# Expert tiles loaded as rows and turned by TensorE instead of by a transposing DMA, with a ring of sixteen result buffers and a re-ordered tail

## The diff under test

- A tile's rows are loaded as they lie (`XW`, four buffers). TensorE turns them with four 128 x 128 transposes into PSUM bank 3, and ScalarE copies all four at once into `XTf`. The turns run two tiles ahead, and from tile 50 on up to eight.
- `Y` and `XS` have sixteen places. Rows are loaded after the turn of tile t-4, and `XS` after the result of tile t-10 and the put of tile t-16.
- The loop in the middle is written out; TensorE's load of the next expert number moves from behind `back` into `front`.
- At the start of the tiles, TensorE does other products before the first `front`.
- In the last tiles, the sums of earlier results are placed between the product and the low half.
- The subtraction of the identity from `adjN` moves from GpSimd to VectorE.
- The last block's results are loaded by ScalarE's queue, its sums are ordered in pairs, and it is stored in two halves.

```diff
+RING = 2 * UNROLL
+NW = 4
+NS = 10
+LEAD = 2
+MORE = range(50, 62, 2)
...
+        XW = sb("XW", [P, NW, 2, D], U32)
...
-        Y = xu[:].rearrange("p (r a d) -> p r a d", r=NY, a=2)
+        Y2 = [w[:].rearrange("p (r a d) -> p r a d", r=NY, a=2) for w in (xu, ylast)]
...
+        psX = ps[:, 3, 0:SLOT].bitcast(F16).rearrange("p (h s) -> p h s", h=2)
+
+        def turns_after(t):
+            first, end = (min(a + LEAD + sum(n <= a for n in MORE) + 1, NTILES) for a in (t - 1, t))
+            return range(first, end)
...
             def step(t, u):
...
                     front(t + 2, (u + 2) % UNROLL)
-                back(t, u)
...
+                if t >= FIRST_SUM:
+                    sums(t - FIRST_SUM)
+                if t < FIRST_SUM:
+                    back(t, u)
+                if t + 2 < NTILES:
                     late(t + 2, (u + 2) % UNROLL)
...
+                if t >= FIRST_SUM:
+                    back(t, u)
+                    sums_end(t - FIRST_SUM)
...
         def _(sp):
...
-                    if t >= UNROLL:
-                        sp.wait_ge(s("h_done2"), t - UNROLL + 1)
-                    sp.dma_start_transpose(XTf[:, u], slots.bitcast(F16)[bass.ds(r, SLOT), 0:2 * D]).then_inc(s(f"xt{u}"), 16)
-                    if t >= UNROLL:
-                        sp.wait_ge(s(f"put{u % NY}"), 32 * ((t - UNROLL) // NY + 1))
-                    sp.dma_start(XS[:, u], slots[bass.ds(r, SLOT), D:].rearrange("(a p) w -> p a w", a=2)).then_inc(s(f"xs{u}"), 16)
+                    if t >= NW:
+                        sp.wait_ge(s("turned"), t - NW + 1)
+                    sp.dma_start(XW[:, t % NW], slots[bass.ds(r, SLOT), 0:D].rearrange("(a p) w -> p a w", a=2)).then_inc(s(f"xw{t % NW}"), 16)
+                    if t >= NS:
+                        sp.wait_ge(s("y_ready"), t - NS + 1)
+                    if t >= RING:
+                        sp.wait_ge(s(f"put{t % RING}"), 32 * (t // RING))
+                    sp.dma_start(XS[:, t % RING], slots[bass.ds(r, SLOT), D:].rearrange("(a p) w -> p a w", a=2)).then_inc(s(f"xs{t % NS}"), 16)
...
         def _(pool):
...
-            for k in range(NC):
-                blk = adjN[:, k, k * P:(k + 1) * P]
-                ins = nc.gpsimd.tensor_tensor(blk, blk, ident32, ALU.subtract)
-            ins.then_inc(s("n_full"), 1)
...
         def _(act):
...
+            def x_copy(t):
+                act.wait_ge(s("turned"), t + 1)
+                if t >= UNROLL:
+                    act.wait_ge(s("h_done2"), t - UNROLL + 1)
+                copy(XTf[:, t % UNROLL], psX).then_inc(s("xt_copied"), 1)
+
             def silu(t, u):
...
+                for n in turns_after(t):
+                    x_copy(n)
...
+            results(act, NTILES)
+            load_y(act, NB * NC // OB - 1)
...
         def _(dve):
...
+            for k in range(NC):
+                blk = adjN[:, k, k * P:(k + 1) * P]
+                ins = v.tensor_tensor(blk, blk, ident32, ALU.subtract)
+            ins.then_inc(s("n_full"), 1)
...
-                    dve.wait_ge(s("h_hi"), wide_count(t))
-                    v.tensor_tensor(Hh[:, q, 1], product(u), Hh[:, q, 0], ALU.subtract).then_inc(s("h_parts"), 1)
+
+            def hidden_lo(t, u):
+
+                dve.wait_ge(s("h_hi"), wide_count(t))
+                v.tensor_tensor(Hh[:, u % 2, 1], product(u), Hh[:, u % 2, 0], ALU.subtract).then_inc(s("h_parts"), 1)
...
+            def sums_end(n):
+                bank = sum_bank(n)
                 dve.wait_ge(s("paired"), n + 1)
                 v.tensor_tensor(x_rows_of(n), bank, x_rows_of(n), ALU.add).then_inc(s("combined"), 1)
...
         def _(pe):
...
+            def turn(t):
+
+                pe.wait_ge(s(f"xw{t % NW}"), 16 * (t // NW + 1))
+                if t == 0:
+                    pe.wait_ge(s("z_split"), NC * NB)
+                else:
+                    pe.wait_ge(s("xt_copied"), t)
...
+                for h in range(2):
+                    for a in range(2):
+                        ins = nc.tensor.transpose(psX[:, h, a * P:(a + 1) * P], XW[:, t % NW, a].bitcast(F16)[:, h * D:(h + 1) * D], ident16)
+                ins.then_inc(s("turned"), 1)
+
             def front(t, u):
...
-                pe.wait_ge(s(f"xt{u}"), landed(t, u))
+                pe.wait_ge(s("xt_copied"), t + 1)
...
                     ins.then_inc(s(f"h_done{c}"), 1)
+                    if c == 0 and 2 <= t + 1 < NTILES:
+                        early(t + 1, (u + 1) % UNROLL)
+                for n in turns_after(t):
+                    turn(n)
...
-            front(0, 0)
             s2(NG - 1, False, (0,))
             prefix(NG - 2)
+            turn(0)
             s2(NG - 1, False, (1,))
-            tiles_loop(pe, early, front, back, between)
+            turn(1)
+            front(0, 0)
+            tiles_loop(pe, lambda t, u: None, front, back, between)
```

More of the change, by code:

```diff
@@ L64 @@
 WIDE = 2 * UNROLL
-LOOP = 5 * UNROLL
+RING = 2 * UNROLL
[3 more added lines that the diff above has]
+MORE = range(50, 62, 2)
 FIRST_SUM = 62
@@ L162, in end, with __init__ @@
         assert self.n == self.per, (self.n, self.per)
+class TableSteps(Steps):
+    def __init__(self, eng, sem, first, per):
+        super().__init__(eng, sem, 0, per)
+        self.base = first
 def gnn_moe_kernel(nc, x, adj, adj_t, alpha, w_t, d, fc_w, fc_b, router_t, w1_t, w3_t, w2_t, c32, c16, pad, out):
@@ L297, in carve @@
             return a.rearrange(pattern, **k)
-        XS = carve(UNROLL * 2 * 2 * REST, U32, "p (r a w) -> p r a w", r=UNROLL, a=2)
+        XS = carve(RING * 2 * 2 * REST, U32, "p (r a w) -> p r a w", r=RING, a=2)
         XSf = XS.bitcast(F32)
@@ L304, in gnn_moe_kernel, with Y @@
         Hh = carve(2 * 2 * HC * SLOT, F16, "p (r h c s) -> p r h c s", r=2, h=2, c=HC)
-        Y = xu[:].rearrange("p (r a d) -> p r a d", r=NY, a=2)
+        Y2 = [w[:].rearrange("p (r a d) -> p r a d", r=NY, a=2) for w in (xu, ylast)]
+        def Y(t):
+            return Y2[t // NY % 2][:, t % NY]
         sums_old = 2 * (NB * NC // OB) * (NG - 2) // NG
@@ L330, in table_bank @@
         def table_bank(part):
-            return psR[0:1, TAB:512] if part == 0 else ps[0:1, 3, :]
+            return psR[0:1, TAB:512] if part == 0 else ps[0:1, 3, SLOT:512]
+        psX = ps[:, 3, 0:SLOT].bitcast(F16).rearrange("p (h s) -> p h s", h=2)
+        def turns_after(t):
+            first, end = (min(a + LEAD + sum(n <= a for n in MORE) + 1, NTILES) for a in (t - 1, t))
+            return range(first, end)
         S = {}
@@ L354, in gnn_moe_kernel, with tiles_loop @@
         out_rows = out[0:TOKENS, :].rearrange("(t p) d -> p t d", p=P)
[L356 to L364, removed]
+        def tiles_loop(eng, early, front, back, between, late=lambda t, u: None, sums=lambda n: None, sums_end=lambda n: None):
             for t in range(WIDE):
@@ L381, in step @@
             def step(t, u):
-                if not isinstance(t, int) or t + 2 < NTILES:
+                if t + 2 < NTILES:
                     front(t + 2, (u + 2) % UNROLL)
-                back(t, u)
-                if not isinstance(t, int) or t + 2 < NTILES:
+                if t >= FIRST_SUM:
+                    sums(t - FIRST_SUM)
+                if t < FIRST_SUM:
+                    back(t, u)
+                if t + 2 < NTILES:
                     late(t + 2, (u + 2) % UNROLL)
-                if not isinstance(t, int) or t + 3 < NTILES:
+                if t >= FIRST_SUM:
+                    back(t, u)
+                    sums_end(t - FIRST_SUM)
+                if t + 3 < NTILES:
                     early(t + 3, (u + 3) % UNROLL)
-            end = OLD // UNROLL * UNROLL
-            for t in range(WIDE, LOOP):
+            for t in range(WIDE, NTILES):
                 between(t)
                 step(t, t % UNROLL)
[L394 to L400, removed]
         def narrow(t):
@@ L416, in wide_count, with load_y, results @@
             return t - (WIDE - 1)
+        def load_y(eng, b):
+            eng.dma_start(yin[b], ybuf[b * YB:(b + 1) * YB, :].rearrange("(p i k) d -> p i k d", i=OB, k=2)).then_inc(s(f"y_in{b}"), 16)
+        def results(eng, tiles):
+            for n in range(RING):
+                eng.wait_ge(s(f"put{n}"), 32 * ((tiles + RING - 1 - n) // RING))
         block = ctx.enter_context(nc.Block())
@@ L486, in _ @@
             old_blocks = blocks * (NG - 2) // NG
[L488 to L493, removed]
             def store(b):
@@ L497, in store, with store_half @@
                 sp.dma_start(out_rows[:, b * OB:(b + 1) * OB, :], X[:, b * OB:(b + 1) * OB, :]).then_inc(s("out_st"), 16)
+            def store_half(n):
+                sp.wait_ge(s("combined"), n + 1)
+                rows = slice(n * OB // 2, (n + 1) * OB // 2)
+                sp.dma_start(out_rows[:, rows, :], X[:, rows, :]).then_inc(s("out_st"), 16)
             load_tiles(STARTS[2], OLD + UNROLL)
-            results(OLD)
+            results(sp, OLD)
```

(130 more changed lines are left out.)

## The program it belongs to

```python
# graph layer, on layernorm(x)
h = einsum('bnd,ed->bne', xn, fc_in_w) + fc_in_b
for 8 steps:
    f = sigmoid(alpha) * 0.5 * (adj @ h - h) + h @ w_eff - h + xn
    h = h + f / 8
x = x + h
# experts, on layernorm(x)
probs = softmax(xn @ router_w.T);  top 2 of 8, renormalised -> gates
h = silu(xn @ w1[e].T) * (xn @ w3[e].T)      # 128 -> 341, each expert
y = h @ w2[e].T                              # 341 -> 128
x = x + sum_e gates[e] * y[e]
```

## Baseline

| | before |
|---|---|
| time, median of 3 | 616.86 us |
| profiled execution: its own time, its span | 618.42 us, 616.6 us |
| TensorE matmul busy | 549.7 us (89%) |
| VectorE busy | 415.7 us (67%) |
| ScalarE busy | 349.1 us (57%) |
| GpSimd busy | 319.4 us (52%) |
| TensorE in the chain that ended last | 52% |

### One profiled run, no edit

How to read it: one execution, slowest core, us unless ns; L and a number is a source line. 1 busy time by engine, 2 the same in 40 slices (tenths; PEclk the granted TensorE clock), 3 DMA queues, 4 the chain that set the end, 5 groups by cost and what they waited for, 6 DMA issues and landing times.

```text
span 616.6 us, 15503 instructions
## 1 busy us (share of the span) xinstructions
PE 549.7 (89%) x5061; PEld 408.4 (66%) x5062; DVE 415.7 (67%) x1297; ACT 349.1 (57%) x765; POOL 319.4 (52%) x364
## 2 busy tenths in 40 slices
PE   5699999898999999999998988999999599999840
PEld 2355575665757676575766977888888488888730
DVE  4696456877767777686785866866666265656775
ACT  2434238556384655547454499766676276667650
POOL 3201002275484747648471687777777365666440
PEclk9799999999999999999998999999999699999975
DMA  6452000411010101101012433455344444439949
GB/s 212 137 194 89 5 1 1 159 35 37 20 42 29 33 29 36 39 24 43 28 43 50 86 76 81 94 106 92 90 91 119 95 91 99 88 85 264 298 158 272
DMA packets 88129, 55.03 MB, mean 89 GB/s; under 512 B 63925, under 2 KB 80821, under 8 KB 86634
## 3 DMA queue, kind: packets, MB, share of 16 engines
q1 hardware_dynamic: 79418, 35.80, 24.2%
q0 software_dynamic: 8640, 18.30, 10.2%
HBM read 22.28 MB, written 24.58 MB: 76 GB/s over the span
## 4 chain that ended last, share of the span: by engine, by line
PE 52%; DVE 13%; POOL 12%; ACT 8%; issue 5%; DMA 5%; SPq 3%; POOLq 0%; DVEq 0%; ACTq 0%
PE ps L1493 12%; PE ps L1494 12%; PE ps L1495 12%; POOL slots L548 6%; PE ps L1743 5%; PE ps L1745 5%; PE ps L1744 5%; POOL ybuf L604 2%; ACT B L629 2%; POOL rstd L569 2%; DVE B L1450 2%; DVE ps L1447 2%; ACT xr L690 2%; DMA alfc<-in_alpha 1%; DMA ylast<-ybuf 1%
## 5 line engine op out<-in xcount | busy, mean ns | idle before, releaser
L548 POOL DMA_INDIRECT slots<-pay,idx x128 | 129.7, 1013 | 97.4 <-DVE idx L1145 63.3
L604 POOL DMA_INDIRECT ybuf<-xu,B x142 | 137.3, 967 | 76.4 <-ACT xu L827 44.2
L1743 PE MATMUL ps<-B,W 128*128 128x256 f16 x426 | 117.9, 277 | 23.2 <-DMA B<-slots 10.7
L1745 PE MATMUL ps<-B,W 128*128 128x256 f16 x426 | 117.6, 276 | 0.0
L1744 PE MATMUL ps<-B,W 128*128 128x256 f16 x426 | 117.5, 276 | 0.0
L1450 DVE TENSOR_TENSOR B<-ps,B 128x768 f16<-128x768 f32 x55 | 52.6, 957 | 48.5 <-ACT B L629 42.4
L1493 PE MATMUL ps<-W,B 128*128 x426 | 78.0, 221 | 3.5 <-ACT xu L827 3.5
L1494 PE MATMUL ps<-W,B 128*128 x426 | 77.9, 222 | 0.0
L1495 PE MATMUL ps<-W,B 128*128 x426 | 77.7, 221 | 0.0
L1447 DVE SCALAR_TENSOR_TENSOR ps<-ps,stage 128x768 f32<-128x768 f32 x55 | 53.0, 964 | 25.0 <-ACT stage L813 23.6
L629 ACT ACTIVATE B<-ps 128x768 f16<-128x768 f32 (+1 forms) x63 | 49.4, 783 | 31.1 <-DVE ps L1447 15.6
(11 more groups left out here) (258 smaller groups left out, 1394.8 us busy)
## 6 DMA issues: line engine op xcount, KB each, us to landing
X<-in_x SPq DMA_DIRECT2D x8, 512.0 KB, 4.0
out_rows<-X SPq DMA_DIRECT2D x8, 512.0 KB
stage<-in_w_t SPq DMA_DIRECT2D x2, 1364.0 KB
ybuf<-xu,B POOLq DMA_INDIRECT x142
slots<-pay,idx POOLq DMA_INDIRECT x128, 2.4
B<-slots SPq DMA_TRANSPOSE x71
B<-slots SPq DMA_DIRECT2D x71, 9.0 KB
slots<-in_pad SPq DMA_DIRECT2D x8, 137.0 KB
```

The source lines that it names most:

```text
L548: nc.gpsimd.indirect_dma_start(out=slots, out_offset=bass.IndirectOffsetOnAxis(ap=places[:, k, tt:tt + 1], axis=0), in_=rows[:, tt, :], in ...
L604: nc.gpsimd.indirect_dma_start(out=ybuf, out_offset=bass.IndirectOffsetOnAxis(ap=XS[:, u, a, 0:1], axis=0), in_=Y[:, u % NY, a, :], in_off ...
L1743: mm(o, hi, XTf[:, u, 0], start=True, stop=False)
L1745: ins = mm(o, lo, XTf[:, u, 0], start=False, stop=True)
```

## Expected

The prediction took TensorE to bound the expert tiles and summed 616.9 + 15.8 + 3 - 10 - 4 - 2.6 - 4 - 1 - 7 to about 607 us, between 597 and 618.

## Timing with the edit

The kernel now needs 6.0% more time.

The changed kernel takes 654.12 us (median of 4, 653.74 to 656.34) against 617.2 us before. The ratio is 1.060, with a 95% interval of 1.058 to 1.063. The time was expected to fall, and it rose by 37 us. The profiled execution has a span of 652.1 us against 616.6 us.

A forecast was written before the change was run, and what follows sets the result against it.

The forecast's parts named there:

- the frame: Whole kernel: TensorE is the bound in the expert tiles, so the change costs its added TensorE work and pays at TensorE's stops.
- the new order of the last tiles: Last eight tiles: VectorE's sums of 0.62 and 0.69 us lengthen each step; one then fills a gap, saving 4 us.
- The named way to the slower side: Every tile: ScalarE's copy between silu and high half delays the chain 0.3 us, adding 21 us, near 628; slower 0.13.
- The stop near 480 us: 7.9 us stop from SyncE's loads hanging on puts eight tiles back; sixteen places free it, saving 10 us with slow products.
- Transposes 15.8: TensorE, all 71 tiles: four added transposes per tile at 0.22 us a tile cost 15.8 us.
- copies in narrow tiles 3: ScalarE in narrow tiles: little room for the added copy of 512 float16 per tile, estimated at 0.6 us; 3 us allowed.
- the load of the next expert number -7: TensorE's tile steps: moving this load into `front` hides some of the weight load's idle time for issue, saving 7 us.
- the 30.1 us before the change: Weight load's idle time for issue in front of the tiles' first products, about 0.4 us a tile, partly to be hidden.
- The first tile's load: Start of the tiles: the load, 2.83 us on the chain, hides behind other products, saving 4 us with slow products.
- The start: Kernel start: GpSimd's 3.42 us become under 1 us on VectorE, saving 2.6 us.
- The final load and store: End of the kernel: the final load and store give a saving of 1 us.

## Review

### Why the prediction was wrong

Main cause: the early turns of the last tiles (TensorE's transposes of their rows) met loads that could not come early. From tile 50 on the turns run up to eight tiles ahead of the products, so that TensorE reaches the turn of tile 64 in the step of tile 56. SyncE issues that tile's load only after the put of tile 55 has landed, and each later row load stands behind a load that waits for the result of ten tiles back, and behind a 1 MB read. Ten tiles back is no slack here: `back` runs two tiles behind `front`, so the turn of tile 69 stands ahead of `back` of tile 59, while its rows stand behind a load that waits for the result of tile 58. From that result to that turn took 6.6 us (579.85 to 586.44 us), where a step without early turns takes 3.2 us. With turns two tiles ahead to the end the time was 616.35 us instead of 654.12 us: the whole loss and slightly more. With the early turns kept, the row loads of the last tiles issued ahead of the put and the reads, and none of them held to a result of ten tiles back, it was 624.74 us. So 29.4 us are the order and the waits of SyncE's queue taken together, and 8.4 us are left between those two kernels. The early turns cost more than 8.4 us by themselves: at tile 62's result the kernel that has them is 13.7 us behind, with 7.5 us of waits for ScalarE's copy between two turns of one step, and it gets 5.5 us back after the last result, since its sums are done sooner.

The step that failed is the frame: that "the change therefore costs what it adds to TensorE and pays where TensorE stands still". It summed the work added and the old stops removed, and gave no term to new stops. A turn is 0.22 us of work, but it is also a new wait in TensorE's order: TensorE stood 24.1 us at the turns for rows. The kernel and its diff showed the numbers, a lead of up to eight tiles and loads held to the result of ten tiles back and the put of tile 55, and the prediction did not set them against each other. It counted the new order of the last tiles as a gain of 4 us only.

The named way to the slower side was ScalarE's copy in the chain of every tile, 21 us. It did not happen. The copy takes 0.59 us and ScalarE's room sufficed in the wide tiles: with turns two tiles ahead TensorE is busy for 50.00 us from 500 to 550 us, and the tiles from 40 to 60 take 64.6 us against 64.0 us before.

Term by term, in the kernel with turns two tiles ahead to the end (616.35 us) unless another is named:

- The stop near 480 us, forecast at 10 us: between the results of tiles 37 and 38 that kernel gains 10.2 us. With only the wait for the put of eight tiles back restored, the stop came back and cost 11.6 us. Mechanism and size were right.
- Transposes 15.8, copies in narrow tiles 3, the load of the next expert number -7, net +11.8 us: measured from the result of tile 0 to that of tile 37, +7.1 us, and from tile 38 to 62, +1.3 us. The net was near, one part was not. Put back behind `back` alone, that load costs 0.9 us in all and not 7 (2.1 us between the results of tiles 38 and 70, nothing before), and with it back the idle time for issue before the weight load is 10.2 us: the 30.1 us before the change were not its price. In the wide tiles the transposes do take their 0.22 us, but the gap between `back` and the next `front` shrank by as much, from 0.28 to 0.06 us; 0.09 us of that is the number's load, and the cause of the rest stays open.
- The first tile's load, forecast at 4 us: nothing. Its wait of 2.34 us went (the row below is of the kernel before), but the other products had filled the time until VectorE's first hidden values came. Done first, they leave TensorE waiting 1.06 us for an earlier VectorE result and 1.87 us for those values. In the changed kernel the result of tile 0 is 1.9 us earlier, no more than the start of the kernel gave.

```profile
332.31 0.28 PE L1743 MATMUL ps<-B,W 128*128 128x256 f16 x1 [2.34 <-DMA B<-slots]
```

- The start, forecast at 2.6 us: the first large product begins at 20.54 instead of 22.68 us in the changed kernel, a gain of 2.1 us.
- The last eight tiles, forecast at 4 us: in the changed kernel 26.3 us from tile 62's result to tile 70's, 29.3 us before. With three sums there instead of nine it is 26.7 us, so the gain is not shown to be the new order's.
- The final load and store, forecast at 1 us: in the changed kernel 18.4 us from the last result to the end, 20.1 us before.

Of the 7.1 us up to tile 37, 3.6 us fall between the results of tiles 0 and 15; they were not taken apart further. So even without early turns the forecast of 607 us is missed by 9 us: in the profiled execution the first result comes 1.3 us earlier, where the start and the first load were to give 6.6 us, and from tile 62's result to the end it takes 50.3 us against 49.4 us before, where 5 us were to be saved (in the changed kernel, with its sums among the tiles, 44.7 us).

### What to carry to other kernels

Where an in-order engine asks for data n tiles ahead, follow the load backwards through the issuing queue: every wait in front of it there, also that of a neighbour's small load, must be met so long before that the load still has time to be issued and to land. Count it from where the result is made: here ten tiles back looked enough for a lead of eight, but results come two tiles behind `front`. A lead that is raised in one engine has to be raised in the loads, the buffers and the queue order together; here loads issued first, and held to older results only, saved 29.4 us. Work inserted in an engine's stream is to be costed twice, as its busy time and as a wait.

### What the runs showed of the hardware

In the last tiles a row load of 128 KB landed in 2.1 to 2.4 us with no read in front of it (the 1 MB reads moved behind all row loads), in 4.4 to 4.8 us with one 1 MB read issued on the same queue just before it (the changed kernel), and in 9.29 us behind four (row numbers held to the result of fourteen tiles back). The Trainium skill, page "DMA: Bandwidth & Descriptors", section on queues, rings and completion order, says that each DMA engine takes the descriptors of a ring in their order; these landings agree.

TensorE's granted clock showed what a stop costs beyond itself: in the changed kernel from 575 to 580 us, after it had stood, the clock was 0.50 of full speed, 1.2 instead of 2.4 GHz. The four transposes of a tile took 0.61 us instead of 0.39 us from the first start to the last end, and products followed each other at 0.21 us instead of 0.11 us.

```profile
575.00:580.00 5.00, 3.33 (x27) 3.08 (x28) 0.00 (x0) 1.26 (x4) 0.00 (x0) 0.50 0.19 69
```

Four transposes of 128 x 128 took 0.22 us of TensorE's stream (0.89 us for sixteen before the change), with 0.23 us from start to end of one. The Trainium skill, page "VectorE: DVE Perf Modes", section on the three transpose paths, gives 390 ns for a 128 x 128 transpose of bf16 on TensorE; in a stream of products the measured 0.055 us each decides. SyncE was also occupied for less time by the plain row load than by the transposing one: 0.38 us (median of 71) after against 1.22 us before.
